# A selective scan on four engines: the next pair's convolution moved from the start of a pair to the end of the pair before

**Profiler page.** How to read it: one execution, slowest core, us unless ns; L and a number is a source line. 1 busy time by engine, 2 the same in 40 slices (tenths; PEclk the granted TensorE clock), 3 DMA queues, 4 the chain that set the end, 5 groups by cost and what they waited for, 6 DMA issues and landing times. The chain is left out here.

```text
span 1107.2 us, 11486 instructions
## 1 busy us (share of the span) xinstructions
PE 1004.2 (91%) x3344; PEld 563.8 (51%) x3344; DVE 757.1 (68%) x987; ACT 733.0 (66%) x1424; POOL 662.2 (60%) x566
## 2 busy tenths in 40 slices
PE   8999999872999897997998997997998579999998
PEld 3448888630355263452452452543534334478886
DVE  4624444533679799897797797998996857244444
ACT  4568888658775775856557556767650044688886
POOL 0254444330679799797687687897988601544443
PEclk9999999985979899997697697998958879999999
DMA  6220202130112111111111111111112042202020
GB/s 196 77 77 1 87 1 95 37 104 16 39 39 77 39 62 72 54 62 58 39 58 58 39 57 58 58 58 58 58 57 91 24 153 77 76 2 86 1 96 10
DMA packets 28415, 66.66 MB, mean 60 GB/s; under 512 B 5344, under 2 KB 5600, under 8 KB 28096
## 3 DMA queue, kind: packets, MB, share of 16 engines
q1 hardware_dynamic: 28352, 65.92, 17.6%
HBM read 63.42 MB, written 2.49 MB: 60 GB/s over the span
## 5 line engine op out<-in xcount | busy, mean ns | idle before, releaser
L1290 DVE TENSOR_TENSOR_SCAN h<-decay,ps_m 128x1024 f32<-128x1024 f32 x128 | 292.6, 2286 | 14.8 <-PE ps_m L828 9.1
L828 PE MATMUL ps_m<-g,su 80*128 80x512 f32 x512 | 281.5, 684 | 2.4 <-POOL g L1095 1.1
L439 POOL TENSOR_TENSOR hidden_low_f<-hidden_f,hidden_high_f 128x512 fp32r<-128x512 f32 x96 | 124.1, 1293 | 163.8 <-ACT hidden_f L399 163.8
L995 ACT ACTIVATE decay<-delta,aneg 128x256 f32<-128x256 f32 x512 | 212.8, 495 | 7.6 <-DVE delta L1203 6.4
L1124 POOL TENSOR_TENSOR hc_for_vector<-h,cb 128x1024 f32<-128x1024 f32 x80 | 197.3, 2467 | 19.9 <-DVE u L1212 15.0
L828 PEld LDWEIGHTS ps_m<-g,su 80*128 80x128 f32 x512 | 102.9, 214 | 132.9 <-issue 123.3
L537 DVE TENSOR_TENSOR hidden_low_f<-ps_f,hidden_high_f 128x512 fp32r<-128x512 f32 x96 | 66.4, 692 | 141.1 <-ACT ps_f L396 141.1
L1095 POOL TENSOR_TENSOR g<-kern,bt 64x512 f32<-64x512 f32 x128 | 136.8, 1070 | 13.7 <-ACT bt L962 13.4
L1124 POOL TENSOR_TENSOR hc_for_pe<-h,cb 128x1024 f32<-128x1024 f32 x48 | 116.3, 2423 | 5.5
L1006 ACT ACTIVATE su<-ps_m 64x256 f32<-64x256 f32 x64 | 23.8, 372 | 118.2 <-PE ps_m L821 86.7
L433 POOL TENSOR_TENSOR w_low_f<-w_f,w_high_f 128x512 fp32r<-128x512 f32 x32 | 39.3, 1272 | 101.4 <-DVE gates_f L502 101.4
(11 more groups left out here) (147 smaller groups left out, 1668.6 us busy)
## 6 DMA issues: line engine op xcount, KB each, us to landing
cb<-c_scratch SPq DMA_DIRECT2D x64, 512.0 KB, 3.6
gates_spread_f<-g_scratch SPq DMA_DIRECT2D x64, 256.0 KB, 4.6
w_f<-in_w SPq DMA_DIRECT2D x32, 256.0 KB, 5.8
x_res<-in_x SPq DMA_DIRECT2D x4, 256.0 KB, 3.7
x_scratch<-x_res SPq DMA_DIRECT2D x4, 256.0 KB, 4.6
decay<-in_conv_w SPq DMA_DIRECT2D x1, 1024.0 KB, 7.8
decay<-x_scratch SPq DMA_DIRECT2D x1, 1024.0 KB, 6.3
out_x<-a SPq DMA_DIRECT2D x4, 256.0 KB, 5.0
```

The costliest lines, as they stand in the source:

```text
L439: pool.tensor_tensor(hl[:, q % RING, :], hf[:, q % RING, :], hh[:, q % RING, :].bitcast(F32), ALU.subtract)\
L828: mm = pe.matmul(ps[:, 2 * et + b, :], su[c % 2][:, et * 128:(et + 1) * 128], g[c % 2][:, b * NS // 2:(b + 1) * NS // 2, :], start=True, s ...
L995: act.activation(decay[:, half, et, :, n, :], delta[:, et, half * HL:(half + 1) * HL].rearrange("p (c t) -> p c t", t=CH), ACT.Exp, scale= ...
L1290: dve.tensor_tensor_scan(h[un % HR][:, :, :].rearrange("p n t -> p (n t)"), decay[:, half, et, ch, :, :].rearrange("p n t -> p (n t)"), ps ...
```

**Timings so far.**

| what | value |
|---|---|
| time, median of 3 runs | 1117.29 us (1115.67 to 1129.52) |
| the profiled execution | 1109.01 us, its span 1107.2 us |
| TensorE matmul busy | 1004.2 us, 91% of the span |
| VectorE busy | 757.1 us, 68% |
| ScalarE busy | 733.0 us, 66% |
| GpSimd busy | 662.2 us, 60% |
| first scan starts | 283.18 us |
| scans, in all | 128 of 2286 ns, 292.6 us |

**Task.**

```python
def _block(x, in_w, cw, cb, xp_w, dtw, dtb, a_log, dp, ow):
    xb, z = split(x @ in_w.T)                      # 256 channels each
    xb = silu(causal_conv4(xb, cw) + cb)
    delta, Bm, Cm = split(xb @ xp_w.T)             # 8, 16 and 16 columns
    delta = softplus(delta @ dtw.T + dtb)
    dA = exp(delta[..., None] * -exp(a_log))       # 16 states a channel
    mi = delta[..., None] * Bm[:, :, None, :] * xb[..., None]
    v = 0.6 * v + mi_t ; h = dA_t * h + v ; y_t = sum_n(h * C_t)   # scan over 512 steps
    return ((y + dp * xb) * silu(z)) @ ow.T

x = x + 0.5 * ffn(layernorm(x))                    # 8 experts, entmax gates
t = layernorm(x)
for i in range(2):
    t = t + _block(rmsnorm(t, norm_w[i]), ...)
x = x + t
x = x + 0.5 * ffn(layernorm(x))
```

**Change tried.** Two pairs ahead, in the units 12 to 15, TensorE now runs all eight convolution taps of pair i+2 (before: three taps in unit 15, and the other five in the units 0 and 1 of the next pair). ScalarE makes the first sigmoid of pair i+2 in unit 14 and VectorE its first silu in unit 15; the second sigmoid and silu follow in unit 0 of the next pair. Squares, mean square, root and norm of pair i+2 move from the units 9 to 13 to the units 1 to 4. The `gated_output` of the pair before moves from the units 1 and 2 to 2 and 3, the delta and C product from unit 3 to 2. Half of the state sums of a pair, which all lay in its units 9 to 15, move to the units 0 and 1 of the next pair. `xb` gets a third buffer and `xr` a second, `h` goes from four buffers to three, and the B products get columns of their own in their bank.

```diff
-HR = 4
+HR = 3
...
-            xrp = sb("xr", [128, KC - 1 + L])
+            xrp = [sb(f"xr{p}", [128, KC - 1 + L]) for p in range(2)]
...
-            xb = [x[:, 2 * p:2 * p + 2, :] for p in range(2)]
+            xb = [x[:, 0:2, :], x[:, 2:4, :], sb("xb2", [128, ET, L])[:, :, :]]
+            ps_b = ps[0:CH, 5, HL:HL + NC * NS]
...
                         if first == 0:
                             pe.wait_ge(s_xr, i + 1)
-                            if et == 1 and i:
-                                pe.wait_ge(s_sz, 2 * i)
+                            if i:
+                                pe.wait_ge(s_sz, (i - 1) * ET + et + 1)
...
                     def dt_product(i, et):
                         pe.wait_ge(s_xpc, i * 3 + 2)
+                        if et == 1 and i + 1 < PAIRS:
+                            pe.wait_ge(s_xr, i + 2)
...
-                    inner_taps(1, 0, 0, 3)
-
-                    summed = {9: (0, 6), 10: (6, 9), 11: (9, 15), 12: (15, 18), 13: (18, 25), 14: (25, 29), 15: (29, 32)}
+                    for et in range(ET):
+                        inner_taps(1, et, 0, KC)
+
+                    summed = {9: (0, 4), 10: (4, 7), 11: (7, 12), 13: (12, 14), 15: (14, 16)}
+                    summed_late = {0: (16, 20), 1: (20, 32)}
...
                             v_product(i, c, et)
-                            if more and k == 0:
-                                inner_taps(n, 0, 3, 4)
-                                inner_taps(n, 1, 0, 1)
-                            if more and k == 1:
-                                inner_taps(n, 1, 1, 4)
-                            if more and k == 3:
+                            if i and k in summed_late:
+                                sum_states(i - 1, *summed_late[k])
+                            if more and k == 2:
                                 dt_c_product(n)
-                            if i and k == 4:
+                            if further and k == 3:
+                                mean_square(i + 2)
+                            if more and k == 4:
+                                dt_product(n, 0)
+                            if i and k == 5:
                                 out_product(i - 1)
-                            if more and k == 5:
-                                dt_product(n, 0)
+                            if more and k == 6:
                                 dt_product(n, 1)
...
-                            if i + 2 < PAIRS and k == 12:
-                                mean_square(i + 2)
+                            if further and k == 12:
+                                inner_taps(i + 2, 0, 0, 2)
+                            if further and k == 13:
+                                inner_taps(i + 2, 0, 2, 4)
+                            if further and k == 14:
+                                inner_taps(i + 2, 1, 0, 2)
+                            if further and k == 15:
+                                inner_taps(i + 2, 1, 2, 4)
...
# ScalarE
                             if more and k == 0:
-                                inner_sigmoid(n, 0)
-                            if more and k == 1:
                                 inner_sigmoid(n, 1)
...
+                            if further and k == 14:
+                                inner_sigmoid(i + 2, 0)
...
# VectorE
-                            if i and k in (1, 2):
-                                gated_output(i - 1, k - 1)
-                            if more and k in (1, 2):
-                                inner_silu(n, k - 1)
-                            if i and k == 5:
-                                residual(i - 1)
+                            if more and k == 0:
+                                inner_silu(n, 1)
+                            if i and k in (2, 3):
+                                gated_output(i - 1, k - 2)
+                            if further and k == 4:
+                                normed(i + 2)
...
+                            if further and k == 15:
+                                inner_silu(i + 2, 0)
```

More of the change, by code:

```diff
@@ L625, in build @@
             carry_in = sb("carry_in", [128, ET, NS])
-            xrp = sb("xr", [128, KC - 1 + L])
-            xr = xrp[:, KC - 1:KC - 1 + L]
+            xrp = [sb(f"xr{p}", [128, KC - 1 + L]) for p in range(2)]
+            xr = [xrp[p][:, KC - 1:KC - 1 + L] for p in range(2)]
             sg = [sb(f"sg{et}", [128, L]) for et in range(ET)]
@@ L765, in mean_square @@
                         pe.wait_ge(s_sq, i + 1)
-                        if i:
-                            pe.wait_ge(s_sz, 2 * i - 1)
-                        pe.matmul(front[0], ones[:, :], line[:, :], start=True, stop=True).then_inc(s_ms, 1)
+                        if i >= 2:
+                            pe.wait_ge(s_xb, (i - 1) * ET + ET)
+                        pe.matmul(front[1], ones[:, :], line[:, :], start=True, stop=True).then_inc(s_ms, 1)
                     def inner_taps(i, et, first, last):
@@ L772, in inner_taps @@
                             pe.wait_ge(s_xr, i + 1)
-                            if et == 1 and i:
-                                pe.wait_ge(s_sz, 2 * i)
+                            if i:
+                                pe.wait_ge(s_sz, (i - 1) * ET + et + 1)
                         for k in range(first, last):
-                            mm = pe.matmul(front[et], wconv[:, i // NB, k, et * 128:(et + 1) * 128], xrp[:, k:k + L],
+                            mm = pe.matmul(front[et], wconv[:, i // NB, k, et * 128:(et + 1) * 128], xrp[i % 2][:, k:k + L],
                                            start=(k == 0), stop=(k == KC - 1))
@@ L783, in dt_c_product @@
                             pe.wait_ge(s_xb, i * ET + et + 1)
-                            mm = pe.matmul(front[0][0:32 + NS, :], wi(i, "xp", et * XW, 32 + NS), xb[i % 2][:, et, :],
+                            mm = pe.matmul(front[0][0:32 + NS, :], wi(i, "xp", et * XW, 32 + NS), xb[i % 3][:, et, :],
                                            start=(et == 0), stop=(et == ET - 1))
@@ L793, in b_products @@
                             for et in range(ET):
-                                mm = pe.matmul(bank_y[0:CH, k * NS:(k + 1) * NS], xb[i % 2][:, et, k * CH:(k + 1) * CH],
+                                mm = pe.matmul(ps_b[:, k * NS:(k + 1) * NS], xb[i % 3][:, et, k * CH:(k + 1) * CH],
                                                wi(i, "xp", et * XW + 32 + NS, NS), start=(et == 0), stop=(et == ET - 1))
@@ L803, in gate_product @@
                         pe.wait_ge(s_sd, (i * ET + et) * 2 + 1)
-                        pe.matmul(front[et], wi(i, "in_z", et * 128, 128), xr, start=True, stop=True).then_inc(s_z, 1)
+                        pe.matmul(front[et], wi(i, "in_z", et * 128, 128), xr[i % 2], start=True, stop=True).then_inc(s_z, 1)
                     def transposes(i, c):
@@ L863, in _ @@
                     b_products(0)
+                    mean_square(1)
                     for et in range(ET):
@@ L868, in _ @@
                     transposes(0, 0)
-                    mean_square(1)
                     pe.wait_ge(s_w4, 2)
-                    inner_taps(1, 0, 0, 3)
-                    summed = {9: (0, 6), 10: (6, 9), 11: (9, 15), 12: (15, 18), 13: (18, 25), 14: (25, 29), 15: (29, 32)}
+                    for et in range(ET):
+                        inner_taps(1, et, 0, KC)
+                    summed = {9: (0, 4), 10: (4, 7), 11: (7, 12), 13: (12, 14), 15: (14, 16)}
+                    summed_late = {0: (16, 20), 1: (20, 32)}
                     for i in range(PAIRS):
-                        n, more = i + 1, i + 1 < PAIRS
+                        n, more, further = i + 1, i + 1 < PAIRS, i + 2 < PAIRS
                         for k in range(UN):
@@ L879, in _ @@
                                 scan_inputs_ready(i, c)
+                            if et == 0:
                                 if c < NC - 1:
@@ L901, in _ @@
                                 gate_product(n, 0)
-                            if more and k == 10:
+                            if more and k == 9:
                                 gate_product(n, 1)
-                            if i + 2 < PAIRS and k == 12:
-                                mean_square(i + 2)
+                            if further and k == 12:
[6 more added lines that the diff above has]
+                                inner_taps(i + 2, 1, 2, 4)
                             if k in summed:
                                 sum_states(i, *summed[k])
-                            if i + 2 < PAIRS and k == 15:
-                                inner_taps(i + 2, 0, 0, 3)
+                    for k in summed_late:
+                        sum_states(PAIRS - 1, *summed_late[k])
                     out_product(PAIRS - 1)
@@ L921, in squares @@
                     def squares(i):
-                        if i:
-                            act.wait_ge(s_delta, i * ET - 1)
+                        if i >= 2:
```

(88 more changed lines are left out.)

**Outcome.** New time over old: 1.0198, so slower.

The changed kernel took 1137.89 us (median of 4 runs, 1133.55 to 1148.48), the kernel before on the same chip 1118.98 us. The ratio is 1.0198, with a 95% interval of 1.0142 to 1.0255: the change made the kernel slower by about 2%. Forecast was 1078 us.

A forecast was written before the change was run, and what follows sets the result against it. The prediction took a loop through VectorE, GpSimd and TensorE to bound the scan stage. 8 less 3, about 5 us over seven pairs, is 35 us; with some 4 us at the start, 1117 less 39 is 1078 us, range 1058 to 1106.

The forecast's parts named there:

- TensorE's stop at the delta and C product: TensorE waits there for VectorE's second silu, 43.7 us in ten waits; an earlier silu would leave the product waiting for little.
- The work itself is only moved: Whole change: taps, sigmoid and silu lie about four units earlier, and the amount of work stays the same.
- 3 us a pair for taps and state sums on TensorE: Eight taps in units 12 to 15 and twelve state sums in unit 1 take 3 of the 8 us a pair.
- The size of the gain: Whole kernel: about 5 us a pair over seven pairs, 35 us, and some 4 us at the start: 39 us.
- The start: Start of the kernel: some 4 us saved, since pair 1's norm no longer comes after the decays.
- The three buffers for h: Scan stage: fewer buffers cost nothing, since the carry already makes scan k wait for GpSimd to finish unit k-3.
- The rival named in advance: Short units: clock stays low, taps and sums cost 7 us more a pair, TensorE bounds, 1125 us; no separate chance given.

**Why the prediction was wrong.**

The main cause of the slower time is one operation that the change put later: the residual of the pair before (VectorE adds that pair's output to `a`) went from unit 5 to unit 6 of the sixteen units of a pair, and behind the steps that make delta. TensorE's B products (for the next pair, in unit 7) write into the bank that the residual reads, so they wait for it, and the scan input of unit 8 stands behind them in TensorE's fixed order. In the pair looked at, residual to scan input took 9.1 us, in which VectorE had 2.29 us of scan and 0.67 us of other work, and idled 6.07 us. In all six pairs with this chain the scan of unit 8 started 9.15 to 9.16 us after the scan of unit 7. With the residual alone put back to unit 5 this was 3.00 to 3.91 us, and the kernel took 1094.71 us in place of 1137.89 us, and 0.9763 of the kernel before (interval 0.9692 to 0.9834). A second cause, smaller, are VectorE's delta steps, which became slow under GpSimd's multiplication.

Point by point:

- **That TensorE's stop at the delta and C product would go: right.** TensorE had waited 43.7 us there for the second silu; in the changed kernel this wait is gone from the list. But the prediction took the end of this stop for the end of TensorE's stops. It read which wait was longest in the trace before, not which waits the new order would make. The same kind of wait came back at the B products, 25.7 us in six waits. The clock did not recover either: 0.81 granted from 300 to 860 us, where the kernel before had 0.86. With the residual late it was 0.81 whichever order the delta steps had, with the residual early 0.88 in both. But in the pair looked at it had fallen ahead of this stop, in unit 5; so the residual's place decides how much of the stage ran at the low clock, and what made the clock fall is not shown.
- **"The work itself is only moved": the step that failed.** The forecast gave moved work no cost but 3 us a pair for taps and state sums on TensorE. First, moving the residual made a new chain through two engines, the 9.1 us above. Second, moved work does not keep its length: VectorE's busy time rose from 757.1 to 797.2 us for the same steps. The first factor of delta, which the kernel before ran right behind a scan, came behind a reduction and so under GpSimd's multiplication by C: 2.48 us where it had taken 0.68 us. One masked copy went from 0.97 to 2.52 us, the other from 1.67 to 2.57 us. With GpSimd's multiplication replaced by a fill in the units 5, 6 and 8, these three took 0.72, 0.74 and 0.81 us. The Trainium skill says the same on the page "SBUF — State Buffer", section "Who interferes with whom": a VectorE instruction with two SBUF inputs contends with a GpSimd instruction that reads SBUF, and not with one that only writes it. The traces agree: the masked copy from 461.50 to 464.31 us lay under a multiplication that ended at 463.72 us, and under a fill it took 0.74 us.
- **Which of the two costs more.** Either edit alone undoes the loss; the residual gives back more. By the ratios to the kernel before it gave 4.3% with the slow steps left as they were, and 3.0% with the delta steps reordered so that they start ahead of GpSimd's multiplication; the new order gave 2.3% with the residual left late, and 1.0%, not clear of noise, with it early. The idle time (VectorE's, from the first scan to the last) goes with the residual and not with the slow steps:

| residual | delta steps | time, us | ratio to before | VectorE busy, first to last scan | idle | start of unit 7's scan to start of unit 8's, six pairs |
|---|---|---|---|---|---|---|
| kernel before | | 1118.98 | 1 | 518.1 | 76.4 | 5.51 to 8.77 |
| late | slow (the change) | 1137.89 | 1.0198 | 557.7 | 67.7 | 9.15 to 9.16 |
| early | slow | 1094.71 | 0.9763 | 547.6 | 37.8 | 3.00 to 3.91 |
| late | reordered | 1117.44 | 0.9963 | 521.6 | 86.9 | 8.77 to 9.16 |
| early | reordered | 1086.07 | 0.9664 | 530.6 | 37.8 | 4.55 to 5.63 |

- **The size of the gain without these two: nearly right, in part by luck.** Forecast was 39 us off the kernel before; with both edits the ratio was 0.9664 (interval 0.955 to 0.9779), which on 1118.98 us are 38 us. VectorE's idle time for scan inputs was then 16.9 us from 300 to 860 us, 2.2 us a pair at 71.6 us a pair; forecast were 3 us a pair for taps and state sums. But from the first scan to the last VectorE's idle time fell by 38.6 us and its busy time rose by 12.5 us, which the forecast had at nothing; the two sizes make up for each other.
- **The start: right in direction.** The first scan started 7.0 us earlier (276.20 us, before 283.18); forecast were some 4 us.
- **The three buffers for h: no cost seen.** VectorE's waits in the changed kernel hold none of a scan for GpSimd's multiplication.
- **The rival named in advance, taps and sums at the low clock in the short units, was not what happened.** The clock did fall, but in the units 5 to 9: the 96 tap matmuls from 300 to 860 us took 592 ns each, as in the kernel before, and in the units 10 to 15 of the first seven pairs four scan-input matmuls took 1.88 to 1.99 us, the full clock. (The rival's own sum, seven pairs by 7 us on 1078 us, gives 1127 us and not 1125.)

**What to carry to other kernels.**

When work is moved in a fixed order on several engines, list each operation that moves later too, find who waits for it and what stands behind that waiter: here putting one residual back by one unit took 4% off the whole kernel. A wait removed from the longest place in the trace is worth its time only if no other wait of the new order catches the same chain. Idle time of the engine that matters can fall in a change that loses, as here, so the test is to move one operation back at a time. Where VectorE and GpSimd run side by side, place VectorE's steps with two SBUF inputs right behind a scan, ahead of GpSimd's long reads, and look at their mean length again after each move.

**What the runs showed of the hardware that was not expected.**

The same masked copy of 128x512 took 0.74 us under a GpSimd fill and 2.52 us under a GpSimd multiplication of 128x1024 that read SBUF: in the place shown it lasted until 0.59 us after the multiplication's end. GpSimd pays too: in the changed kernel its kernel products of 64x512 took 1.04 us mostly, and 1.32 us in the place shown, where a VectorE step lay over their start. A wait of 2.69 us on TensorE, in a stretch already at the lower clock (0.50 of the full one granted from 460 to 464 us), was followed by 32 small matmuls in 3.57 us and four scan inputs in 3.78 us; with the fill in GpSimd's place a wait of 3.52 us stood in front of the same 3.57 us, though the matmuls ahead of that wait ran at full clock (1.98 us for four).
